# A graph network on one core: in the cell sums of layer 1, VectorE takes units in pairs, two remainders and then two one-hots, with four slots in place of three

## The diff under test

VectorE's order changes from one-hot, remainder for each unit, with the column's result three units behind, to: the column's result four units behind, then, at every second unit, two remainders in a row and two one-hots in a row. The slots go from three to four, so all waits for a free slot look back four units, and the loop is unrolled over 28 units in place of 42. The four remainder slots move from one buffer to free room in another. The work of each unit, and the order on ScalarE, GpSimd, TensorE and the DMA queue, stay as they are.

```diff
+PAIR = 2
+PER_PAIRS = 2 * PAIR * CUT
...
-    hot_n = [... for s in range(DEEP)]
-    three = [... for s in range(DEEP)]
+    hot_n = [... for s in range(2 * PAIR)]
+    three = [... for s in range(2 * PAIR)]
...
-    rem = [scratch[:, DEEP * SPW + s * CUT * D:DEEP * SPW + (s + 1) * CUT * D] for s in range(DEEP)]
+    CELLS_END = 2 * TILES * ROW
+    rem = [parts_all[:, CELLS_END + s * CUT * D:CELLS_END + (s + 1) * CUT * D] for s in range(2 * PAIR)]
...
         def unit(k, i):
-            return i * PER + k, i * 2 * DEEP + k // CUT, k % CUT, k // CUT % 2, k % DEEP
+            return i * PER_PAIRS + k, i * 2 * PAIR + k // CUT, k % CUT, k // CUT % 2, k % (2 * PAIR)
...
                 def mark(k, i):
...
-                    seg_done.wait(dve, n - DEEP + 1)
+                    seg_done.wait(dve, n - 2 * PAIR + 1)
...
                 def left(k, i):
...
-                    three_ready.wait(dve, n - DEEP + 1)
+                    three_ready.wait(dve, n - 2 * PAIR + 1)
...
-                over(dve, [(0, mark), (0, left), (3, result)], PER, UNITS, 1)
+                def marks(k, i):
+                    n = unit(k, i)[0]
+                    if k % PAIR == 0:
+                        for more in range(PAIR):
+                            if not isinstance(n, int) or n + more < UNITS:
+                                mark(k + more, i)
+
+                def lefts(k, i):
+                    n = unit(k, i)[0]
+                    if k % PAIR == 0:
+                        for more in range(PAIR):
+                            if not isinstance(n, int) or n + more < UNITS:
+                                left(k + more, i)
+
+                over(dve, [(4, result), (0, lefts), (0, marks)], PER_PAIRS, UNITS, 1)
...
                 def hi(k, i):
...
-                    seg_done.wait(act, n - DEEP + 1)
+                    seg_done.wait(act, n - 2 * PAIR + 1)
...
-                over(act, [(0, hi), (0, indices), (1, mid)], PER, UNITS, 1)
+                over(act, [(0, hi), (0, indices), (1, mid)], PER_PAIRS, UNITS, 1)
```

More of the change, by code:

```diff
@@ L256, in _gnn @@
     HOTW, SPW = CUT * P // 2, CUT * 3 * D // 2
-    hot_n = [msg_all[:, s * HOTW:(s + 1) * HOTW].bitcast(BF16) for s in range(DEEP)]
-    three = [scratch[:, s * SPW:(s + 1) * SPW].bitcast(BF16) for s in range(DEEP)]
+    hot_n = [msg_all[:, s * HOTW:(s + 1) * HOTW].bitcast(BF16) for s in range(2 * PAIR)]
+    three = [scratch[:, s * SPW:(s + 1) * SPW].bitcast(BF16) for s in range(2 * PAIR)]
     IBW = CUT * P
@@ L265, in _gnn @@
     pq_rem = scratch[:, 0:CT * 2 * D]
-    rem = [scratch[:, DEEP * SPW + s * CUT * D:DEEP * SPW + (s + 1) * CUT * D] for s in range(DEEP)]
+    CELLS_END = 2 * TILES * ROW
+    assert CELLS_END + 2 * PAIR * CUT * D <= 3 * TILES * D
+    rem = [parts_all[:, CELLS_END + s * CUT * D:CELLS_END + (s + 1) * CUT * D] for s in range(2 * PAIR)]
     w_pq = [sb(f"w_pq{l}", [D + 1, 2 * HID]) for l in (0, 2, 3)]
@@ L1704, in unit @@
         def unit(k, i):
-            return i * PER + k, i * 2 * DEEP + k // CUT, k % CUT, k // CUT % 2, k % DEEP
+            return i * PER_PAIRS + k, i * 2 * PAIR + k // CUT, k % CUT, k // CUT % 2, k % (2 * PAIR)
         def cells_in(eng, k, i):
-            cell_in[k // CUT % 2].wait(eng, 16 * (i * DEEP + k // CUT // 2 + 1))
+            cell_in[k // CUT % 2].wait(eng, 16 * (i * PAIR + k // CUT // 2 + 1))
         both_ready, turned_ready, turned_out = (Tally(lend(f"m_{n}")) for n in (
@@ L1741, in store @@
                             .then_inc(stored[b].sem, 16)
-                over(sp, [(0, store), (0, load)], PER, UNITS, 1)
+                over(sp, [(0, store), (0, load)], PER_PAIRS, UNITS, 1)
                 for b in range(2):
@@ L1802, in indices @@
                         turned_ready.wait(act, c + 1)
-                        stored[b].wait(act, 16 * (i * DEEP + k // CUT // 2))
+                        stored[b].wait(act, 16 * (i * PAIR + k // CUT // 2))
                         nc.scalar.activation(turned[b], bank[2 + b][0:TILES, 0:2 * P], ACT.Copy)\
                             .then_inc(turned_out.sem, 1)
-                over(act, [(0, hi), (0, indices), (1, mid)], PER, UNITS, 1)
+                over(act, [(0, hi), (0, indices), (1, mid)], PER_PAIRS, UNITS, 1)
             @block.gpsimd
@@ L1814, in lo @@
                     nc.gpsimd.tensor_tensor(part(s, 2), rem3(s), part(s, 1), ALU.subtract).then_inc(three_ready.sem, 1)
-                over(pool, [(0, lo)], PER, UNITS, 1)
+                over(pool, [(0, lo)], PER_PAIRS, UNITS, 1)
             @block.tensor
@@ L1842, in turn @@
                         mm.then_inc(turned_ready.sem, 1)
-                over(pe, [(0, turn), (0, seg)], PER, UNITS, 1)
+                over(pe, [(0, turn), (0, seg)], PER_PAIRS, UNITS, 1)
         give_back()
```

## What the kernel has to compute

```python
h = jnp.maximum(_layernorm(x, axis=-1), 0.0)
# layer 1
message = jax.nn.relu(x[col] + edge_attr)                    # x is h here; 200,000 x 64, f32
message_reduce = jax.ops.segment_sum(message, row, num_segments=x.shape[0])
h = (1.0 + eps) * x + jax.nn.relu(message_reduce)
h1 = h @ W1 + b1
...
return jax.nn.relu(h1) @ W2 + b2                             # after a layernorm of h1
```

## Baseline

| | before |
|---|---|
| time, median of three | 8223.87 us |
| the profiled execution's own time | 8240.08 us |
| its span | 8238.3 us |
| VectorE busy in the span | 5163.6 us (63%) |
| GpSimd busy | 5211.6 us (63%) |
| TensorE busy | 5867.1 us (71%) |
| ScalarE busy | 2568.6 us (31%) |
| 4300 to 4500 us, inside the pass: VectorE busy | 200.00 us |
| there: TensorE, ScalarE, GpSimd busy | 120.52, 116.27, 93.92 us |
| there: granted TensorE clock | 0.50 |

### Profiler output for the unedited kernel

One profiled execution on the slowest core, in us unless ns is written; L12 is line 12 of the kernel. 1 busy time (PEld: TensorE's weight loads), 2 busy tenths in 40 slices (PEclk: granted clock), 3 DMA queues, 4 the chain that ended last, 5 costly groups with the idle time before them and its releaser, 6 DMA issues. The chain is left out here.

```text
span 8238.3 us, 174484 instructions
## 1 busy us (share of the span) xinstructions
PE 5867.1 (71%) x43699; PEld 4990.6 (61%) x43699; DVE 5163.6 (63%) x12025; ACT 2568.6 (31%) x6191; POOL 5211.6 (63%) x5420
## 2 busy tenths in 40 slices
PE   5888888888655555555546666989877777777773
PEld 4777777777544444444434445888756666666661
DVE  4333333333455555555579994999757777777775
ACT  1111111111233333333345553444323333333320
POOL 3777777777477777777754441444347777777760
PEclk9999999999755555555555555999855555555555
DMA  3444444444222222222223321666422233233320
GB/s 96 122 126 122 122 122 126 122 122 123 66 68 67 67 67 67 67 67 67 67 86 107 111 105 41 210 206 205 140 77 82 82 83 83 82 82 82 83 70 8
DMA packets 633198, 802.45 MB, mean 97 GB/s; under 512 B 295416, under 2 KB 444270, under 8 KB 626678
## 3 DMA queue, kind: packets, MB, share of 16 engines
q1 hardware_dynamic: 431704, 458.26, 18.5%
q0 software_dynamic: 150432, 258.62, 11.1%
q10 hardware_dynamic: 50830, 82.24, 3.2%
HBM read 646.08 MB, written 153.20 MB: 97 GB/s over the span
## 5 line engine op out<-in xcount | busy, mean ns | idle before, releaser
L1135 POOL DMA_INDIRECT work<-p_tab,idx x3136 | 2969.0, 947 | 1227.3 <-issue 950.5
L1171 PE MATMUL bank<-rows,stack_all 64*128 64x128 f32 x6272 | 1622.9, 437 | 728.2 <-DVE stack_all L1304 727.4
L1171 PEld LDWEIGHTS bank<-rows,stack_all 64*128 64x128 f32 x6272 | 1393.9, 324 | 894.9 <-DVE stack_all L1304 600.3
L1586 POOL DMA_INDIRECT cells<-msg_all,idx_e x1564 | 1497.4, 957 | 547.8 <-issue 474.2
L1323 DVE TENSOR_TENSOR work<-work,bank 128x512 f32<-128x512 f32 x784 | 539.3, 688 | 1425.0 <-DMA work<-p_tab,idx 1421.5
L1601 PE MATMUL bank<-rows,stack_all 32*128 32x64 f32 x3136 | 767.1, 422 | 902.1 <-ACT stack_all L1624 902.1
L1601 PEld LDWEIGHTS bank<-rows,stack_all 32*128 32x128 f32 x3136 | 696.2, 323 | 983.5 <-ACT stack_all L1624 732.8
L1185 PEld LDWEIGHTS bank<-onehot,msg_all 128*128 128x128 f32 (+1 forms) x6272 | 1071.6, 277 | 188.4 <-issue 178.2
L1185 PE MATMUL bank<-onehot,msg_all 128*128 128x32 f32 (+1 forms) x6272 | 1176.3, 351 | 13.0 <-DVE onehot L1387 9.2
L1236 ACT ACTIVATE msg_all<-work 128x512 f32<-128x512 f32 x392 | 246.9, 630 | 1751.3 <-DVE work L1323 1746.9
L1827 PE MATMUL bank<-work,msg_all 128*128 128x192 bf16 x2401 | 438.5, 358 | 336.4 <-POOL work L1814 301.3
(11 more groups left out here) (221 smaller groups left out, 8604.2 us busy)
## 6 DMA issues: line engine op xcount, KB each, us to landing
work<-idx_t SPq DMA_DIRECT2D x343, 448.0 KB, 4.3
cells<-fill_row ACTq DMA_DIRECT2D x98, 796.2 KB
parts<-cells SPq DMA_DIRECT2D x49, 1592.5 KB, 6.6
stack_all<-dst_f SPq DMA_DIRECT2D x1176, 64.0 KB
work<-p_tab,idx POOLq DMA_INDIRECT x3136
stack_all<-in_feat_cols SPq DMA_DIRECT2D x784, 64.0 KB
work<-in_edge SPq DMA_DIRECT2D x392, 128.0 KB
cells<-msg_all,idx_e POOLq DMA_INDIRECT x1564
```

Source lines behind the costliest of these rows:

```text
L1135: pool.indirect_dma_start(z[q][:, j * hid:(j + 1) * hid], None, p_tab[layer], bass.IndirectOffsetOnAxis(ap=idx[q][:, j:j + 1], axis=0))\
L1171: mm = nc.tensor.matmul(bank[q % 2][:, j * hid:(j + 1) * hid], stack[q][0:depth, j * P:(j + 1) * P], rows[q][0:depth, 0:hid], start=True, ...
L1586: pool.indirect_dma_start(cells, bass.IndirectOffsetOnAxis(ap=idx_e[q][0:n, j:j + 1], axis=0), row_buf[q][0:n, j * ROW:(j + 1) * ROW], Non ...
```

## Forecast, written ahead of the run

The prediction took the ring between VectorE, ScalarE and GpSimd as the limit: 1.68 us per unit makes 576 us in place of 755, plus 54 for columns is 630, 125 less; so 8100 us, 8 times in 10 between 8055 and 8150.

## Measured

The edit saved 0.67% of the run time.

The kernel after takes 8173.29 us (median of five executions, 8171.41 to 8177.39), against 8223.87 us: a ratio of 0.9933, 95% interval 0.9916 to 0.9950. It is faster, by 50.6 us in place of the 124 us that were forecast.

The account below looks back on a forecast made before the run.

Parts of the forecast that it names:

- the ring: Layer 1's cell pass: remainder's end, ScalarE's rounding 0.58, GpSimd's subtraction 1.03, next remainder's last 0.48, hand-overs 0.11: 2.20 us per unit.
- the remainder's 1.28 us: VectorE's median remainder in layer 1's pass; shortest 0.62 us, it ends 0.48 us after GpSimd's subtraction of the previous unit.
- The strongest case for a slower kernel: One-hots over GpSimd held as remainders were: 5.2 us a pair, kernel about 8360 us; slower given 0.05.
- The pair: Two units of layer 1's pass after the change, from first remainder's end to next pair's: 3.36 us, 1.68 per unit.
- the prediction's bound: VectorE without any wait in layer 1's pass: about 3.1 us per pair, 550 us, bounding the gain near 200.
- The 1.1 us per column: Layer 1's pass: allowance for ScalarE's index copies and VectorE's column result, for each of 49 columns, 54 us.
- the 630 us forecast: Layer 1's whole pass after the change: 576 us for the units plus 54 for the columns, 125 less.

## Afterwards

### Why the prediction was right about the ring and wrong about the time

**Main cause of the outcome.** The forecast was 8100 us, between 8055 and 8150; measured were 8173.29. Before the change, one unit of layer 1's cell sums was a ring of 2.20 us: VectorE's remainder could not end until GpSimd's subtraction of the unit before had ended. With two remainders in a row, both run before GpSimd starts, and a pair of units takes 3.08 us where cells are there. The kernel is faster by 0.67% for that reason, and not by 1.8%, mainly because the shorter units left too little time for the DMA load of the next column of cells: ScalarE's waits for it rose from 33.5 to 145.0 us. With the load issued ahead of the index store, and nothing else changed, the waits were 32.2 us, the pass 576.8 in place of 676.4 us, and the kernel took 8087.14 us against 8235.62 us of the kernel before on the same chip.

**Right: what held VectorE.** The prediction read the remainder's 1.28 us as 0.62 us of work plus time held by GpSimd. After the change its median is 625 ns, and with VectorE's old order put back beside the four new slots it is 1225 ns and the unit 2.15 us. The Trainium skill has a rule for this in "SBUF — State Buffer", section "SBUF: two separate sides": VectorE and GpSimd share a pair of ports, locked for a whole instruction, and an instruction of VectorE with two SBUF inputs needs it against a GpSimd instruction that reads SBUF. The remainder, with two inputs from SBUF, agrees: in the trace before it ended 0.48 us behind GpSimd.

**Right: the one-hots are not held.** The strongest case for a slower kernel was that one-hots lying wholly over GpSimd's subtractions would be stretched. They took 1076 ns on average, against 1074 before. One of their inputs lies in PSUM; that this is the reason was not tested.

**Sizes.** The pair was forecast at 3.36 us, of which 0.26 us was waiting for GpSimd; it took 3.08, which is about VectorE's own work, 3.1 us by the prediction's bound. The prediction gave each of ScalarE's instructions 0.58 us in turn, but they start 0.47 us apart (4602.17, 4602.64 and 4603.10), and GpSimd's subtraction took 0.98 us in place of 1.03, so GpSimd is done almost when VectorE comes back (4604.25 against 4604.11). The 1.1 us per column for index copies and the column's result was about right: the pass with the loads in time is 576.8 us, 343 units at 1.54 us are 528, and the rest is 49 us, 1.0 us a column. So with the loads in time the pass was 53 us shorter than the 630 us forecast: these terms were set too long, and without that the forecast would have been further off.

**The step that failed: nothing was set for the load.** The sum went from 755 to 630 us by the engines alone, as if cells were always there. In the kernel before the cells did come in time, but only just: in one round of its trace the load was issued at 4606.10 us, took 6.6 us by the median, and was first needed at 4613.19. The queue's program put it behind the store of the column's indices, which is made at the fourth of seven units, so the load had three units of 2.20 us to land in. With units of 1.54 us those are 4.6 us, about 2 us short of the 6.6 that the load takes; for 49 columns that is an estimate of some 100 us, and 100 us is what the earlier issue gave back. In the kernel before the same reordering was worth nothing (its pass stayed at 756.4 us against 756.6), so this wait was made by the change. The numbers for it, a landing time of 6.6 us and a timeline with the queue's issues in it, were there before the change.

**A second term, outside the change.** Layer 2's pass took 787.0 us in place of 768.6, 18 us of the gain. It was 769 and 772 us in the two kernels with layer 1's loops unrolled over 42 units, and 786.7 to 787.2 in three with 28. With TensorE's loop in layer 1 unrolled over 56 units, and nothing else changed, it was 768.2 us; with 84 it was 786.0. So the length of TensorE's earlier loop sets it. The traces show how: in every kernel TensorE stops six times in layer 2's pass, once in a turn of its loop, for 3.3 to 5.7 us, and starts again 1.7 to 1.9 us after a transfer of the instruction queue has ended. In the four kernels with the longer pass a second stop follows within 3 us of nearly every one of these, for 0.9 to 3.8 us, and ends 1.2 to 1.5 us after another such transfer; in the three with the shorter pass none follows so close. That TensorE waits there for its code is read from these times and no experiment took the transfers away; why the length of the earlier loop adds the second stop stays open. In the Trainium skill, "Runtime: NRT & Kernel Launch", section "Instruction fetch mechanics", says that a taken branch to code outside the current window of two pages forces that code to be fetched and so stalls; the trace agrees in kind, with the stops one turn of the loop apart, and gives no view of the pages.

**The sum.** Without the load's wait the pass would have given 180 us (756.6 to 576.8); the late load took 100, layer 2's code 18, and 7 us of the difference between the two profiled executions lie outside both passes: 180 - 100 - 18 + 7 = 69 us between the profiles, 50.6 between the medians. Against the forecast, the kernel was 73 us too slow: 46 of them are the pass (99.6 for the load less 53.2 for the terms set too long), and 18 are layer 2's pass; the rest lies in the difference between profiled executions and medians and in the untouched stages.

### What to carry to other kernels

When a ring between engines is cut, look next at every transfer whose slack was counted in rounds of that ring: work out from when its buffer is free, when its queue can issue it, how long it takes and when it is first read. The queue here issued in the order of its program, so a store that waited for late work held back a load that could have gone; put such a load first. An unrolling changed in one place moved the time of a later loop here by some 0.2% of the kernel, so compare the untouched stages too before a small difference is put down to the edit.

### What the runs showed of the hardware that was not expected

- TensorE's granted clock was 0.50 (the lower level, 1.2 GHz) all through the pass before, and 0.59 on average after, also with the load issued early; with VectorE's old order and four slots it was 0.50. In the timeline of after, 14 matmuls in a row took 2.40 us from 4615.23, and the next 14, after 0.68 us of idle time, 1.73 us from 4618.31, partly at the higher level. With the load issued early TensorE is busy for 141 of 200 us inside the pass, where VectorE is busy for all of them, so no time is put down to this.
- GpSimd's subtraction took 1032 ns at the median before and 975 to 979 ns with the four slots and the remainder in another buffer, in VectorE's old order too. Whether the place or the number of slots does it was not isolated.
- The length of TensorE's loop in layer 1 alone moved layer 2's untouched pass between 768 and 786 us: one stop of TensorE in a turn of the loop, or two, each ending 1.2 to 1.9 us after a transfer of the instruction queue.
